# Feed-forward weights quantised inside the cross-attention, and a copy moved ahead of the residual sum

## The edit

A class `Ffn0Weights` loads the matrices into a buffer `env.room` from the start of the cross-attention's block, and quantises them in 24 pieces, one at the end of VectorE's step of tiles 3 to 26 (each matrix in two halves of 768 columns, each half in four parts). The loop over tiles is written out. In VectorE's step the second copy of turned probabilities stands ahead of the residual sum. The stage behind it turns the weights, copies whole banks by ScalarE and VectorE in turn, and computes the scale of x in the same block. Several buffers of other stages now lie in `env.room`.

```diff
+        def every(step):
+            for n in range(NT):
+                step(n, n % 2)
+            @block.sync
+            def _(sp):
+                env.f0_weights.load(sp, A)
...
                     keep_turned(n, u, 0)
                     if before_end(n, 1):
                         maxima(n + 1, v, 0)
+                    keep_turned(n, u, 1)
                     if after_start(n, 1):
                         add(n - 1, v)
-                    keep_turned(n, u, 1)
                     if before_end(n, 1):
                         maxima(n + 1, v, 1)
...
                         normalise(n + 1, v, 2)
-
-                tiles(dve, step)
+                    weights.quantise(dve, n - 3)
+
+                every(step)
...
+class Ffn0Weights:
+    def quantise(self, dve, n):
+        if not 0 <= n < 24:
+            return
+        k, half, part = n // 8, n % 8 // 4, n % 4
...
+        if part == 0:
+            dve.wait_ge(self.loaded[k], 16)
...
+            done(dve.tensor_reduce(s, b, AX.X, ALU.max, apply_absolute_value=True))
+        elif part == 1:
...
+            done(dve.tensor_scalar(s, s, 1.0 / 7.0, 1e-12, ALU.mult, ALU.max))
...
+            done(dve.reciprocal(v, s))
...
+            done(dve.tensor_tensor(b, b, wide(v), ALU.mult))
+        elif part == 2:
...
+            done(dve.tensor_scalar(w, w, MAGIC, MAGIC, ALU.add, ALU.subtract))
+        else:
...
+            done(dve.tensor_tensor(b, b, wide(s), ALU.mult))
...
-def stage_ffn0_weights(nc, env, A):
+def stage_ffn0_weights(nc, env, unit_x, scale_x):
...
             @block.vector
             def _(dve):
+                dve.tensor_reduce(most[:], env.amax[:], AX.X, ALU.max).then_inc(reduced, 1)
+                for n in range(1, 9, 2):
+                    dve.wait_ge(turned, n + 1)
+                    dve.tensor_copy(copies[n], env.banks[:, n % 8, :]).then_inc(kept, 1)
+                step = Steps(dve, chain)
+                dve.wait_ge(spread, 1)
+                step.then(dve.tensor_scalar(unit_x, allmost[:], 1.0 / QMAX, 1e-12, ALU.mult, ALU.max))
+                step.then(dve.reciprocal(scale_x, unit_x))
...
+            @block.gpsimd
+            def _(pool):
+                pool.wait_ge(reduced, 1)
+                pool.partition_all_reduce(allmost[:], most[:], P, RMAX).then_inc(spread, 1)
...
+                for n in range(0, 9, 2):
+                    act.wait_ge(turned, n + 1)
+                    act.activation(copies[n], env.banks[:, n % 8, :], ACT.Copy).then_inc(free_again if n == 0 else act_kept, 1)
...
-        stage_scale(nc, env, "f0x_", env.amax[:], None, s_x, f_x)
+        stage_ffn0_weights(nc, env, s_x, f_x)
```

More of the change, by code:

```diff
@@ L801, in stage_cross_weights @@
         wo = room[:, 6 * INNER:8 * INNER].rearrange("p (m n) -> p m n", n=D)
-        cr = sb("cr", [KV, B, D])
+        cr = env.room[0:KV, 0:B * D].rearrange("p (b c) -> p b c", b=B)
         bo = sb("bo", [1, D])
@@ L808, in stage_cross_weights @@
         kvT = sb("kvT", [P, 2 * INNER // P, CK])
-        vws = sb("vws", [KV, 4, 2, D])
+        vws = env.room[0:KV, B * D:B * D + 8 * D].rearrange("p (k b c) -> p k b c", k=4, b=2)
         loaded, done, tanhed, bo_done, bo_out, vw_in = (sem(n) for n in (
@@ L1058, in _ @@
                 statistics1(2, 0)
+                weights = env.f0_weights
                 for k in range(3):
@@ L1117, in step @@
                         root(n + 3, 1 - u, 0, stat1, rstd1)
-                tiles(pool, step)
+                every(step)
                 root(NT - 1, 1, 1, stat2, rstd2)
@@ L1162, in step @@
                         keep_x(n - 1, 1 - u)
-                tiles(act, step)
+                every(step)
                 keep_x(NT - 1, 1)
@@ L1246, in step, with __init__ @@
                         turn_x(n - 1, 1 - u)
-                tiles(pe, step)
+                every(step)
                 turn_x(NT - 1, 1)
 class Tail:
-    def __init__(self, nc, ctx, sem, env, name, slots, psX, scale=None, turned=True, shifts=False):
+    def __init__(self, nc, ctx, sem, env, name, slots, psX, scale=None, turned=True, shifts=False, room=None):
         sb = lambda n, s, d=F32: ctx.enter_context(nc.sbuf_tensor(name + n, s, d))
@@ L1259, in __init__ @@
         self.place = lambda n: n
-        self.r, self.xo = sb("t_r", [P, slots, D]), sb("t_xo", [P, slots, D])
+        if room is None:
+            self.r, self.xo = sb("t_r", [P, slots, D]), sb("t_xo", [P, slots, D])
+        else:
+            self.r, self.xo = (room[:, k * slots * D:(k + 1) * slots * D].rearrange("p (u c) -> p u c", u=slots) for k in range(2))
         self.st, self.mv = sb("t_st", [P, slots, 6]), sb("t_mv", [P, slots, 2])
@@ L1373, in _, with __init__, load, done @@
                 pool.partition_all_reduce(allmost[:], most[:], P, RMAX).then_inc(spread, 1)
-def stage_ffn0_weights(nc, env, A):
-    with ExitStack() as ctx:
[L1379 to L1385, removed]
+class Ffn0Weights:
+    def __init__(self, nc, ctx, env):
+        self.W = env.room
+        sem = ctx.enter_context(semaphores(nc, "f_"))
+        self.nb = 6 * D // 32
+        self.scale, self.inv = (ctx.enter_context(nc.sbuf_tensor("f_" + n, [P, 3 * self.nb], F32)) for n in ("scale", "inv"))
+        self.loaded = [sem(f"loaded{k}") for k in range(3)]
+        self.quantised = sem("quantised")
+        self.steps = 0
+    def load(self, sp, A):
+        Wg, Wu = (self.W[:, k * 6 * D:(k + 1) * 6 * D].rearrange("p (m c) -> p m c", c=D) for k in range(2))
+        Wd = self.W[:, 12 * D:18 * D].rearrange("p (m c) -> p m c", c=F0)
+        sp.dma_start(Wg, A["L0_ffn_w_gate"].rearrange("(m p) c -> p m c", p=P)).then_inc(self.loaded[0], 16)
+        sp.dma_start(Wu, A["L0_ffn_w_up"].rearrange("(m p) c -> p m c", p=P)).then_inc(self.loaded[1], 16)
+        sp.dma_start(Wd, A["L0_ffn_w_down"].rearrange("(m p) c -> p m c", p=P)).then_inc(self.loaded[2], 16)
+    def quantise(self, dve, n):
+        if not 0 <= n < 24:
+            return
+        k, half, part = n // 8, n % 8 // 4, n % 4
+        cols = slice(6 * D * k + 3 * D * half, 6 * D * k + 3 * D * half + 3 * D)
+        blocks = slice(self.nb * k + self.nb // 2 * half, self.nb * k + self.nb // 2 * half + self.nb // 2)
+        w, s, v = self.W[:, cols], self.scale[:, blocks], self.inv[:, blocks]
+        b = w.rearrange("p (n k) -> p n k", k=32)
+        wide = lambda a: a.unsqueeze(2).broadcast_to((P, self.nb // 2, 32))
+        def done(ins):
+            self.steps += 1
+            ins.then_inc(self.quantised, 1)
+        if part == 0:
+            dve.wait_ge(self.loaded[k], 16)
+            if half:
+                dve.wait_ge(self.quantised, self.steps)
+            dve.nop(nofuse=True)
+            done(dve.tensor_reduce(s, b, AX.X, ALU.max, apply_absolute_value=True))
+        elif part == 1:
+            dve.wait_ge(self.quantised, self.steps)
+            done(dve.tensor_scalar(s, s, 1.0 / 7.0, 1e-12, ALU.mult, ALU.max))
+            dve.wait_ge(self.quantised, self.steps)
+            done(dve.reciprocal(v, s))
+            dve.wait_ge(self.quantised, self.steps)
+            done(dve.tensor_tensor(b, b, wide(v), ALU.mult))
+        elif part == 2:
+            dve.wait_ge(self.quantised, self.steps)
+            done(dve.tensor_scalar(w, w, MAGIC, MAGIC, ALU.add, ALU.subtract))
+        else:
+            dve.wait_ge(self.quantised, self.steps)
+            done(dve.tensor_tensor(b, b, wide(s), ALU.mult))
@@ L1386, in stage_ffn0_weights @@
+def stage_ffn0_weights(nc, env, unit_x, scale_x):
+    with ExitStack() as ctx:
+        sem = ctx.enter_context(semaphores(nc, "fw_"))
+        sb = lambda n, s, d=F32: ctx.enter_context(nc.sbuf_tensor("fw_" + n, s, d))
+        turned, kept, act_kept, free_again, reduced, spread, chain = (sem(n) for n in (
+            "turned", "kept", "act_kept", "free_again", "reduced", "spread", "chain"))
+        most, allmost = sb("most", [P, 1]), sb("allmost", [P, 1])
+        W = env.room
         Wg, Wu = (W[:, k * 6 * D:(k + 1) * 6 * D].rearrange("p (m c) -> p m c", c=D) for k in range(2))
@@ L1387, in stage_ffn0_weights @@
         Wd = W[:, 12 * D:18 * D].rearrange("p (m c) -> p m c", c=F0)
-        turns = [(w, m, c, env.wguT[:, c, k, m * P:(m + 1) * P]) for k, w in enumerate((Wg, Wu)) for c in range(CH) for m in range(M0)]
-        turns += [(Wd, m, c, env.wdT[:, c, m * P:(m + 1) * P]) for c in range(M0) for m in range(CH)]
+        gu, down = env.wguT[:].rearrange("p c k n -> p (c k n)"), env.wdT[:].rearrange("p c n -> p (c n)")
+        turns = [(w, m, c) for c in range(CH) for w in (Wg, Wu) for m in range(M0)] + [(Wd, m, c) for c in range(M0) for m in range(CH)]
@@ L1391, in stage_ffn0_weights @@
+        copies = [gu[:, 512 * n:512 * n + 512] for n in range(6)] + [down[:, 512 * n:512 * n + 512] for n in range(3)]
         with nc.Block() as block:
[L1392 to L1396, removed]
@@ new lines, in _ @@
+                for n in range(1, 9, 2):
[5 more added lines that the diff above has]
```

(29 more changed lines are left out.)

## What the kernel has to compute

```python
x = _layernorm(x + _L0_attn_ref(...))
x = _layernorm(x + _L0_xattn_ref(x, ctx_1024, ...))      # 16 heads, 77 keys
x = _layernorm(x + _L0_ffn_ref(x, w_gate, w_up, w_down))
...
def lpbq_dequant(w):                                     # blocks of 32, 4 bits
    wb = w.reshape(O, I // BLOCK, BLOCK)
    s = jnp.maximum(jnp.max(jnp.abs(wb), axis=-1, keepdims=True) / qmax, 1e-12)
    return (jnp.clip(jnp.round(wb / s), -qmax - 1.0, qmax) * s).reshape(O, I)

def act_qdq(x):                                          # one scale for the whole tensor
    scale = jnp.maximum(jnp.max(jnp.abs(x)) / qmax, 1e-12)
    return jnp.clip(jnp.round(x / scale), -qmax - 1.0, qmax) * scale

x = act_qdq(x)
up, gate = act_qdq(x @ lpbq_dequant(w_up).T), act_qdq(x @ lpbq_dequant(w_gate).T)
...
return o @ lpbq_dequant(w_down).T
```

## The kernel as it stood

| what | value |
|---|---|
| time, median of 3 | 2433.34 us |
| profiled execution, time / span | 2437.24 us / 2435.5 us |
| busy over the span: PE, DVE, ACT, POOL | 1861.6, 1628.5, 1123.3, 606.4 us |
| exponentials of the cross-attention, first and last start | 846.6 and 1186.7 us |
| looped tiles, stretch 1062 to 1105 us: PE, DVE, ACT busy | 40.67, 31.16, 25.28 of 43.00 us |
| written-out last tiles, stretch 1148 to 1186.7 us: PE busy | 36.67 of 38.70 us |
| quantising one matrix, its six DVE instructions | 1.75, 0.19, 0.45, 1.76, 0.96, 1.76 us |
| weight load, first issue; DVE idle until it landed | at 1201.69 us; 6.24 us |

### Its profile

The page is one execution under the profiler, slowest core; times in us unless marked ns, Lnnn a source line. Parts: engine busy times, 40 slices in busy tenths (PEclk is TensorE's granted clock), DMA queues, the critical chain, the costliest instruction groups (busy, mean ns, idle before and its releaser), DMA issues. The chain is left out here.

```text
span 2435.5 us, 30635 instructions
## 1 busy us (share of the span) xinstructions
PE 1861.6 (76%) x8952; PEld 1075.9 (44%) x8952; DVE 1628.5 (67%) x3869; ACT 1123.3 (46%) x3049; POOL 606.4 (25%) x957
## 2 busy tenths in 40 slices
PE   4698998989985499999668969787876010399997
PEld 2244443444434266666433424564442000266664
DVE  1676776857842267777653968555876688688885
ACT  1165665656662255655323857331115342244443
POOL 4223123132110011112100630241333000155554
PEclk8699999999998799999879989998998555699999
DMA  5303213133002500000100000003002100100000
GB/s 142 90 25 94 54 43 87 29 73 85 2 1 77 164 1 1 0 0 0 40 0 0 0 0 0 1 0 97 1 1 42 29 0 1 33 11 14 16 14 18
DMA packets 55416, 78.35 MB, mean 32 GB/s; under 512 B 19720, under 2 KB 44665, under 8 KB 51577
## 3 DMA queue, kind: packets, MB, share of 16 engines
q1 hardware_dynamic: 52985, 76.42, 11.9%
q10 hardware_dynamic: 2304, 0.40, 0.1%
HBM read 49.31 MB, written 27.10 MB: 31 GB/s over the span
## 5 line engine op out<-in xcount | busy, mean ns | idle before, releaser
L513 DVE TENSOR_REDUCE nm<-banks 128x1 f32<-128x512 f32 (+3 forms) x608 | 369.5, 656 | 177.6 <-PE banks L706 152.5
L453 ACT ACTIVATE PT<-banks 128x512 f32<-128x512 f32 (+3 forms) x768 | 345.4, 493 | 237.2 <-PE banks L719 231.7
L702 PE MATMUL banks<-Ks,Qs 96*128 96x512 bf16 (+3 forms) x768 | 237.9, 341 | 64.4 <-DMA Ks<-parts_d 53.3
L719 PE MATMUL banks<-Qs,Ks 99*128 99x512 bf16 (+3 forms) x768 | 251.0, 333 | 15.0 <-ACT PT L453 10.1
L1136 ACT ACTIVATE Pr<-banks,nmx 128x77 f32<-128x77 f32 x512 | 158.9, 330 | 90.1 <-DVE nmx L1010 87.1
L387 POOL TENSOR_SCALAR_AFFINE_SELECT PT<-PT 128x512 f32<-128x512 f32 x128 | 81.6, 637 | 419.5 <-ACT PT L453 419.5
L1464 PE MATMUL banks<-XT,wguT 128*128 x384 | 168.9, 603 | 18.8 <-DVE XT L1478 11.5
L734 PE MATMUL banks<-PT,V 128*32 128x512 f32 (+3 forms) x1536 | 164.4, 500 | 0.0
L2429 PE MATMUL banks<-wguT,h_xqT 128*128 128x352 f32 x512 | 162.6, 471 | 1.9 <-ACT h_xqT L2513 1.9
L1185 PE MATMUL banks<-G,xnT 128*128 (+2 forms) x384 | 151.8, 520 | 0.9 <-ACT xnT L1145 0.9
L719 PEld LDWEIGHTS banks<-Qs,Ks 99*128 99x128 bf16 x768 | 73.8, 98 | 177.4 <-ACT PT L453 122.5
(11 more groups left out here) (349 smaller groups left out, 3894.3 us busy)
## 6 DMA issues: line engine op xcount, KB each, us to landing
parts_d<-part SPq DMA_DIRECT2D x96, 128.0 KB
Qs<-parts_d SPq DMA_DIRECT2D x16, 384.0 KB
Ks<-parts_d SPq DMA_DIRECT2D x16, 384.0 KB
vw_d<-vws SPq DMA_DIRECT2D x32, 154.0 KB
VW<-vw_d SPq DMA_DIRECT2D x4, 1152.0 KB
X<-in_x_dram SPq DMA_DIRECT2D x4, 1024.0 KB, 10.8
Qs<-parts_d SPq DMA_DIRECT2D x16, 256.0 KB
Ks<-parts_d SPq DMA_DIRECT2D x16, 256.0 KB
```

The lines of the kernel that those rows point to most:

```text
L453: act.activation(PT[:, K % 3, h, 0:n], scores_at(G, k, h)[:, 0:n], ACT.Exp, scale=HD0 ** -0.5).then_inc(exp_done, 1)
L513: dve.tensor_reduce(out, a, AX.X, ALU.max, negate=True).then_inc(s_maxed, 1)
L702: mm = pe.matmul(o[:, a * stride:a * stride + k1 - k0], Qs[0:ROWS, G % NG, h, t * P:(t + 1) * P], Ks[0:ROWS, G % NG, h, k0:k1], start=True ...
L719: mm = pe.matmul(o[:, 0:q1 - q0], Ks[0:ROWSM, G % NG, h, j * P:(j + 1) * P], Qs[0:ROWSM, G % NG, h, q0:q1], start=True, stop=True)
```

## On the chip

The edit saved 1.6% of the run time.

The kernel after takes 2396.16 us, median of 4 executions (2393.42 to 2398.06), against 2434.35 us before (2432.78 to 2435.5): ratio 0.9843, 95% interval 0.9826 to 0.986, so 1.6% less time, clear of noise. The profiled execution took 2398.06 us, its span is 2396.3 us.

A forecast was written before the change was run, and what follows sets the result against it. What mattered was the serial hand-over and the cross-attention tiles, paced by VectorE's chain. 2433.3 - 29 (hand-over) - 2 (moved copy) = 2402 us, with quantising and written-out loop counted as free; range 2388 to 2409 us.

The forecast's parts named there:

- The hand-over would fall from 39.6 to 10 or 11 us: From ScalarE's last cross-attention copy to the first scaling of XT: 39.6 us becomes some 10 to 11, about 29 less.
- 8.5 us for the transposes: Hand-over, one of two parallel branches: 36 transposes, 3 x 2.82 = 8.5 us, plus a bank copy of about 0.7.
- the branch with the reduction on GpSimd: Hand-over, the other parallel branch: reduction of 6.3 us plus small steps; the longer branch sets the length.
- The quantising would fit into VectorE's idle time: Cross-attention tiles: 20.6 us of VectorE quantising in 24 pieces fits waits of 1.52 and 0.95 us, so costs nothing.
- The moved copy would only move TensorE's wait: Cross-attention tiles: VectorE's unbroken chain keeps the pace, so reordering gains 0 to 0.15 us a tile, 2 in all.
- Writing the loop out would be neutral: Cross-attention loop: written-out tiles keep TensorE as busy (36.67 of 38.70 us) as looped ones, so nothing gained or lost.
- The feared way to a slower kernel: Cross-attention: VectorE's chain binds, quantising adds 21 us, longer code 14 (0.6 a tile): 2439 us; chance of slower 0.02.

## Afterwards

### Why the prediction was right in direction and where a step failed

The main cause of the gain of 38.2 us (2434.35 to 2396.16) is that load and quantising of the feed-forward weights left the hand-over, the stretch from the cross-attention's last copy to the first scaling of the projections. It fell from 39.6 to 8.7 us. With the same pieces of quantising put behind the last tile the kernel took 2421.53 us: 24.6 us of VectorE work stood ahead of the transposes again and the hand-over took 33.6 us, while the tiles took 334.6 us with or without the pieces. That the quantising's place is the larger part is thus shown. The other 6 us (39.6 against 33.6) are read from the traces, no run took them apart: the wait of 5.8 us for the load and the 7.0 us in which the scale of x stood alone are gone, while the pieces took some 3 us more than the whole quantisings and all 36 transposes, instead of the last twelve, stood behind them.

The prediction was 2402 us, within 2388 to 2409; the time came out 6 us lower, by these steps:

- The hand-over would fall from 39.6 to 10 or 11 us, of which 8.5 us for the transposes. It fell to 8.7, since the transposes took 5.52. The 8.5 us came from three batches of twelve, 2.82 us each, all at a granted clock of 0.50 (1.2 GHz). The 36 in one unbroken run began at 0.50 as well, but their last 2.4 us ran at 1.00, so that the mean over them is 0.74. The term was 3 us too large; the branch with the reduction on GpSimd, 6.4 us long, then sets the end. That the transposes stand close behind the attention's work is not what made them short: behind the same gap of 1.47 us they took 6.98 us in the kernel with the old order, and behind the pieces of quantising, after 25.3 us without TensorE work, 6.77 us.
- The quantising would fit into VectorE's idle time. It did: the piece of three instructions ended at 993.49 and the copy behind it began at 993.55, with 0.86 us of idle time still behind the copy; tile for tile the pace is 10.61 us with and without.
- The moved copy would only move TensorE's wait, worth 0 to 0.15 us a tile, since VectorE works without a gap from first maxima to last copy. Moved alone it gave a ratio of 1.0003 (0.9994 to 1.0013), with the wait of 0.57 us reappearing as 0.60 us a few instructions later. On written-out tiles it gave 0.06 us, 2.0 us in all (336.6 to 334.6 us): the chain stayed at 3.56 us, but the weighing began 0.32 us behind the last copy instead of 0.39. The forecast of 2 us in all was met only because the loop was written out too. Here the chain, not the wait's size, had to be read.
- Writing the loop out would be neutral. This step failed. It rested on TensorE's busy share, 36.67 of 38.70 us in the last tiles against 40.67 of 43.00 in looped ones, which are alike; but that stretch of the last tiles is mixed, and busy and idle time shrank together: with the loop alone written out, TensorE's busy time over the tiles went from 319.40 to 317.80 us and its idle time from 20.70 to 18.60. From tile to tile the looped ones took 10.85 us and the written-out ones of the same kernel 10.67. Written out alone, all tiles but the first two, one longer one and the last ran at 10.67, and the kernel took 2432.62 us against 2436.24. 24 x 0.18 = 4.3 us was the missing term; one tile of about 11.0 us, 0.36 us longer than its neighbours, gave part of it back.

The feared way to a slower kernel, a VectorE chain that binds at every tile and longer code that stalls each by 0.6 us, did not come; no row showed those 0.6 us, and of the written-out tiles one took 0.4 us more.

Of the loop form's 0.18 us, half lay between the scores and VectorE's first maxima and half in and behind the weighing. The trace of before has 240 register operations of 46 ns in TensorE's queue at the weighing's line, which the kernel after has not; that these, and waits against register values, are the cost is argued, since no run took one away alone. The Trainium skill, in "Runtime: NRT & Kernel Launch", section "Instruction fetch mechanics", says that a taken branch can stall the fetch of instructions, and names it as one reason to unroll. The branch is taken once in four tiles, so by that rule every fourth tile would carry the cost; here all looped tiles take 10.83 to 10.91 us, so the trace does not show the branch as the place.

### What to carry to other kernels

Serial work on an engine is free in another stage if each piece fits the idle time there; find the engine's waits within one tile and cut the work to them, then compare tile with tile. A wait that is seen on one engine is worth nothing where another engine's unbroken chain closes the same cycle: add up the chain before pricing the wait. Take the price of a loop from the start-to-start time of looped and written-out tiles of one trace, not from busy shares. Price TensorE work from rows with the same neighbours: 36 transposes took 8.5 us in three batches between waits, and 5.5 to 7.0 us in one run.

### What was not expected of the hardware

The 36 transposes in one run rose to the full clock, the three batches of twelve did not. In the hand-over of the kernel before, with TensorE without work for 13.3 us ahead of the first batch and 4.3 us ahead of each other one, the granted clock was 0.50 on the mean (1200.69 to 1240.30). In the kernel with the pieces behind the last tile:

```profile
core 0: us, PE busy (x) PEld busy (x) DVE busy (x) ACT busy (x) POOL busy (x), PEclk, DMA share, GB/s
1223.39:1228.50 5.11, 5.11 (x24) 5.11 (x25) 1.57 (x3) 1.77 (x3) 0.00 (x0) 0.50 0.01 3
1229.00:1230.16 1.16, 1.16 (x11) 0.92 (x9) 0.88 (x2) 0.60 (x1) 0.38 (x1) 1.00 0.00 0
```

In the kernel after, 14 of the 36 matmul records lie in the stretch at 0.50, here 24. What sets the place of the rise stays open, and with it 1.3 to 1.5 us between kernels with the same transposes. The Trainium skill, in "TensorE: Matmul & The Clock Gate", section "What's actually happening", tells of the two states of 1.2 and 2.4 GHz, idle and busy; the trace agrees on the levels, with 0.50 there and 1.00 in the tiles' stretches.

The clock can fall in the last tile too, where TensorE waits about 1 us twice. The 20 weighing products of that tile took 4.48 us in the kernel before (granted clock 1.00 over 1192.04 to 1196.50), but 6.05 us in the one with the loop written out alone (0.74 over 1187.57 to 1193.60), with the same instructions behind waits of 0.87 and 1.02 us there and 0.88 and 1.02 us here. In the kernel after they took 4.56 us, with its old order 6.17, with the pieces behind the tiles 5.94. So 1.5 us came and went with no edit there, nearly as much as the moved copy is worth; why is open.

The one longer tile in three of the four written-out kernels shows in the kernel after as 0.47 us in which VectorE stood between two of its own instructions; what held it stays open.
